# A hyperbolic graph attention layer: loads from the first x group on, centring by broadcast, chunks of 8, 8, 8, 4, 2, 2 and a sigmoid by exp

**Trace summary.** One profiled execution on the slowest core, in us unless ns is written; L12 is line 12 of the kernel. 1 busy time (PEld: TensorE's weight loads), 2 busy tenths in 40 slices (PEclk: granted clock), 3 DMA queues, 4 the chain that ended last, 5 costly groups with the idle time before them and its releaser, 6 DMA issues.

```text
span 197.3 us, 2614 instructions
## 1 busy us (share of the span) xinstructions
PE 146.5 (74%) x733; PEld 82.9 (42%) x746; DVE 145.0 (74%) x578; ACT 84.9 (43%) x298; POOL 46.1 (23%) x83
## 2 busy tenths in 40 slices
PE   0268780019999999999999999999999645898000
PEld 0158770009556554464444464444463313344000
DVE  0999999868665777428969828969757686987762
ACT  2043579106930000116592107592246960575470
POOL 2399970001523222322333322320000000000000
PEclk9999998555599999999999999999999999999655
DMA  5799999999999999999999999999999999900101
GB/s 171 254 196 212 213 214 215 214 213 213 214 213 213 213 214 213 213 213 214 213 213 213 222 256 212 213 213 213 224 252 213 213 213 223 241 21 0 53 0 60
DMA packets 11090, 38.08 MB, mean 193 GB/s; under 512 B 1472, under 2 KB 1856, under 8 KB 11072
## 3 DMA queue, kind: packets, MB, share of 16 engines
q0 software_dynamic: 9216, 33.56, 85.0%
q1 hardware_dynamic: 1856, 4.33, 6.2%
HBM read 69.34 MB, written 2.10 MB: 362 GB/s over the span
## 4 chain that ended last, share of the span: by engine, by line
PE 58%; DVE 28%; ACT 8%; DMA 2%; issue 2%; DVEq 0%; ACTq 0%
PE acc L971 49%; DVE z L560 6%; PE spare L959 5%; PE Z L489 4%; DVE masks L553 3%; DVE masks L580 2%; DMA xs<-in_x_dram 2%; DVE masks L715 2%; DVE y L346 2%; DVE masks L546 2%; DVE sqH L611 2%; DVE xs L328 1%; ACT L475 1%; ACT E L448 1%; ACT y L467 1%
## 5 line engine op out<-in xcount | busy, mean ns | idle before, releaser
L971 PE MATMUL acc<-masks,split 128*128 128x512 bf16 x499 | 114.4, 383 | 8.2 <-DVE masks L715 7.4
L971 PEld LDWEIGHTS acc<-masks,split 128*128 128x128 f16 x512 | 50.2, 100 | 66.7 <-DVE masks L715 10.4
L715 DVE TENSOR_SCALAR masks<-raw,w_bf 128x1024 bf16<-128x1024 bf16 (+1 forms) x160 | 59.6, 428 | 24.9 <-PE acc L971 24.9
L503 POOL DMA_DIRECT2D raw<-in_adj_t_dram x64 | 36.9, 578 | 82.6 <-DVE masks L715 74.6
L440 ACT ACTIVATE accS<-acc,hmean 128x512 f32<-128x512 f32 (+1 forms) x10 | 5.5, 599 | 25.1 <-PE acc L971 25.1
L444 ACT ACTIVATE E<-Z,s_rden 128x128 f32<-128x128 f32 x32 | 8.8, 380 | 17.3 <-DVE s_rden L336 17.3
L448 ACT ACTIVATE E<-y 128x127 f32<-128x127 f32 x44 | 13.0, 296 | 5.7 <-DVE y L346 5.7
L959 PEld LDWEIGHTS spare<-c_gr,H 128*128 128x128 f32 x64 | 11.7, 253 | 1.7 <-issue 0.3
L950 PE MATMUL misc<-ident,masks 128*1 128x128 f32 x1 | 0.4, 372 | 14.4 <-DVE masks L677 14.4
L560 DVE TENSOR_SCALAR z<-xs,masks 128x128 f32<-128x128 f32 x32 | 10.9, 423 | 0.1
L959 PE MATMUL spare<-c_gr,H 128*128 128x1 f32 x64 | 10.6, 281 | 0.0
(11 more groups left out here) (132 smaller groups left out, 133.2 us busy)
## 6 DMA issues: line engine op xcount, KB each, us to landing
raw<-in_adj_t_dram POOLq DMA_DIRECT2D x64, 512.0 KB, 25.8
xs<-in_x_dram SPq DMA_DIRECT2D x4, 512.0 KB, 5.3
out_dram<-xs SPq DMA_DIRECT2D x3, 512.0 KB, 7.8
out_dram<-xs SPq DMA_DIRECT2D x1, 256.0 KB, 2.0
out_dram<-xs SPq DMA_DIRECT2D x2, 128.0 KB, 2.0
wa<-in_w_att_dram SPq DMA_DIRECT2D x1, 64.0 KB, 4.4
masks<-in_w_gcn_dram SPq DMA_DIRECT2D x1, 63.0 KB
masks<-in_a_dram SPq DMA_DIRECT2D x1, 0.5 KB, 4.7
```

Source lines behind the costliest of these rows:

```text
L503: eng.dma_start(raw[:, tile % SLOTS, :], adj_t[tile]).then_inc(raw_in[tile % SLOTS], 16)
L715: ins = eng.tensor_scalar(out=mask[:, tile % MASKS, h, j, :], in0=rawv[:, s, h, j, :], scalar1=0.0, scalar2=w_bf[:, b:b + 1], op0=ALU.is_g ...
L971: ins = nc.tensor.matmul(banks[h], part[:, b, :], m, start=(part is hi and b == 0), stop=(part is lo and b == NB - 1))
```

**Starting point.**

| what | value |
|---|---|
| time, median of 3 runs | 199.17 us (199.0 to 200.37) |
| the profiled execution's own time | 199.33 us |
| its span | 197.3 us |
| TensorE (PE) busy | 146.5 us, 74% |
| VectorE (DVE) busy | 145.0 us, 74% |
| ScalarE (ACT) busy | 84.9 us, 43% |
| GpSimd (POOL) busy | 46.1 us, 23% |
| VectorE busy from 47 to 182 us | 98.7 us of 135 |
| TensorE waiting for masks from 140 to 182 us | 7.4 us in 5 waits, the longest 3.5 us |
| last accumulation ends | 180.6 us |
| DMA busy share from 12 to 170 us | 1.06, at 210 to 234 GB/s |
| granted TensorE clock, 32 to 47 us / from 72 us to 182 us | 0.50 to 0.57 / 1.00 |

**Reference program.**

```python
h = jnp.maximum(_layernorm(x, axis=-1), 0.0)
# inside the layer, with c = 1
logx = logmap0(x, c)
Wx = logx[:, 1:] @ W_gcn
tmp = jnp.concatenate([jnp.zeros((N, 1), x.dtype), Wx], axis=1)
fun7 = proj(expmap0(tmp, c), c)
h = logmap0(fun7, c) @ W_att
e = h @ a_att[:F_] + (h @ a_att[F_:]).T
att = softmax(jnp.where(adj > 0, e, MASK_FILL), axis=1)
emb = proj(jax.nn.elu(att @ h), c)
out = expmap0(jax.nn.sigmoid(logmap0(emb, c)), c)
x = x + out
```

**Change tried.**

- Loads: GpSimd starts to load adj when the first of four groups of x has arrived, not the third; the other x groups are issued after the small weights. Stores wait until the last mask is made, then go out in chunk order, one for each chunk.
- Preparation: x minus its mean is one broadcast subtraction for four blocks instead of one instruction a block with the clipping in it; the clipping moves into ScalarE's copy after the transpose (Copy becomes Relu). The squares' sums, before a GpSimd product and a VectorE reduction, are one VectorE instruction a block. The first twelve mean products are no longer ahead of the first accumulation: all stand inside the first chunk's loop.
- Chunks: 8, 8, 8, 4, 2, 2 blocks instead of 8, 8, 8, 4, 4. A tile still has 512 KB; it is cut into 2, 4 or 8 pieces by source block, with 1024, 512 or 256 columns. Eight mask buffers instead of four.
- Tails: the steps of the tails of the last four chunks are interleaved with each other on VectorE (AFTER_TILE) and ScalarE (SCALAR_ORDER); each chunk has its own semaphores.
- Sigmoid: 1 / (1 + exp(-f y)): exp on ScalarE, plus one and reciprocal on VectorE. It was ScalarE's Sigmoid.

The diff, cut to its core:

```diff
-HT = TILE // 2
-WIDE_B, SLIM_B = 8, 4
-WIDE_N, SLIM_N = 3, 2
-CHUNKS = WIDE_N + SLIM_N
-WT = NB // 2
-ST = NB // 4
-TILES = WIDE_N * WT + SLIM_N * ST
+CHUNK = [8, 8, 8, 4, 2, 2]
+CHUNKS = len(CHUNK)
+FIRST = [sum(CHUNK[:c]) for c in range(CHUNKS)]
+PER = [TILE // (P * n) for n in CHUNK]
+COUNT = [NB // j for j in PER]
+TILE0 = [sum(COUNT[:c]) for c in range(CHUNKS)]
+TILES = sum(COUNT)
+OFFSET = [0, 0, 0, 8, 0, 2]
+ROOM = 12
+WIDE_N = 3
+WT = 16
 SLOTS = 20
-MASKS = 4
-MEAN_EARLY = 12
-UNITS = 2 * WIDE_N + SLIM_N
+MASKS = 8
+UNITS = 8
+SLIM_B = 4
...
-WIDE_STAGES = {5: [0], 6: [1], 8: [2], 9: [3], 10: [4], 13: [5], 14: [6], 15: [7, 8]}
-SLIM_STAGES = [
-    {2: [0], 3: [1], 4: [2, 3, 4], 6: [5], 7: [6, 7, 8]},
-    {1: [0], 2: [1], 3: [2], 4: [3], 5: [4], 6: [5], 7: [6, 7]}]
+STAGES = range(10)
+PHASES = range(9)
+WIDE_TAIL = {5: [0], 6: [1], 8: [2], 9: [3], 10: [4], 12: [5], 13: [6], 14: [7], 15: [8, 9]}
+AFTER_TILE = {(c, k): [(c - 1, stage) for stage in stages] for c in (1, 2) for k, stages in WIDE_TAIL.items()}
+AFTER_TILE |= {
+    (3, 1): [(2, 0)], (3, 2): [(2, 1)], (3, 3): [(2, 2)], (3, 4): [(2, 3), (2, 4)], (3, 6): [(2, 5)],
+    (3, 7): [(2, 6)],
+    (4, 0): [(2, 7), (3, 0), (3, 1)], (4, 1): [(2, 8), (2, 9), (3, 2)], (4, 2): [(3, 3), (3, 4)],
+    (4, 3): [(3, 5), (4, 0)],
+    (5, 0): [(4, 1), (3, 6)], (5, 1): [(4, 2), (3, 7), (4, 3), (4, 4)], (5, 2): [(3, 8), (3, 9), (4, 5)],
+    (5, 3): [(4, 6), (4, 7), (4, 8), (4, 9)] + [(5, stage) for stage in STAGES]}
+SCALAR_ORDER = [(c, phase) for c in range(3) for phase in PHASES]
+SCALAR_ORDER += [(3, 0), (3, 1), (3, 2), (3, 3), (3, 4), (3, 5), (4, 0), (3, 6), (4, 1), (3, 7), (4, 2), (3, 8),
+                 (4, 3), (4, 4), (4, 5), (4, 6), (4, 7), (5, 0), (4, 8)]
+SCALAR_ORDER += [(5, phase) for phase in range(1, 9)]
...
+        sums = [acc[c % 2][:, :, :].rearrange("p h i -> p (h i)") for c in range(WIDE_N)]
+        sums += [acc[1][:, 0, :], acc[1][:, 1, 0:2 * P], acc[0][:, 0, 0:2 * P]]
...
-            load_x(1)
             eng.dma_start(wa[:, :], w_att).then_inc(att_in, 16)
             eng.dma_start(a2s[:, :], a2).then_inc(att_in, 16)
-            load_x(2)
             eng.wait_ge(zero_done, 1)
             eng.dma_start(wg[1:P, 1:P], w_gcn).then_inc(gcn_in, 16)
-            load_x(3)
-            def store(chunk, first, blocks, step="o1"):
-                eng.wait_ge(tail_dve, NV * chunk + V[step])
-                B = slice(first, first + blocks)
+            for g in range(1, XG):
+                load_x(g)
+            eng.wait_ge(masked, TILES)
+            for c in range(CHUNKS):
+                eng.wait_ge(tail_dve[c], V["o1"])
+                B = slice(FIRST[c], FIRST[c] + CHUNK[c])
                 eng.dma_start(out_blocks[:, B, :], xs[:, B, :]).then_inc(stored, 16)
-            for c in range(WIDE_N):
-                store(c, c * WIDE_B, WIDE_B)
-            for c in range(SLIM_N - 1):
-                store(WIDE_N + c, WIDE_N * WIDE_B + c * SLIM_B, SLIM_B)
-            for h in range(2):
-                store(CHUNKS - 1, NB - SLIM_B + h * SLIM_B // 2, SLIM_B // 2, step=f"o{h}")
-            eng.wait_ge(stored, 16 * (CHUNKS + 1))
+            eng.wait_ge(stored, 16 * CHUNKS)
...
             if 4 in stages:
-                eng.wait_ge(tail_act, ab + A["ln_w"])
+                eng.wait_ge(ta, ab + A["ln_w"])
                 own("ryn")
-                step(eng.scalar_tensor_tensor(out=s["f"], in0=s["acosh"], scalar=1.0 / HALF_ROOT,
-                                              in1=s["ryn"], op0=ALU.mult, op1=ALU.mult),
-                     2 if lean else 1)
-                if not lean:
-                    own("f")
-                    for b in range(n):
-                        ins = eng.tensor_scalar(out=y[:, b, :], in0=y[:, b, :], scalar1=s["f"][:, b:b + 1],
-                                                scalar2=None, op0=ALU.mult)
-                    step(ins)
+                step(eng.scalar_tensor_tensor(out=s["f"], in0=s["acosh"], scalar=-1.0 / HALF_ROOT,
+                                              in1=s["ryn"], op0=ALU.mult, op1=ALU.mult))
             if 5 in stages:
-                for h, blocks in enumerate(halves_of):
-                    eng.wait_ge(tail_act, ab + A[f"sig{h}"])
-                    if h == 1 or not lean:
-                        square_sums(sig, "ssq", blocks)
-                eng.wait_ge(tail_act, ab + A["ssq0"])
+                eng.wait_ge(ta, ab + A["ex"])
+                step(eng.tensor_scalar(out=yo, in0=yo, scalar1=1.0, scalar2=None, op0=ALU.add))
+                own("one_x")
+                step(eng.reciprocal(sigo, yo))
+                own("sig")
+                square_sums(sigo, "ssq", halves_of[1] if lean else range(n))
...
+            if 5 in phases:
+                eng.wait_ge(td, vb + V["f"])
+                for b in range(n):
+                    ins = eng.activation(yo[:, b, :], yo[:, b, :], ACT.Exp, scale=s["f"][:, b:b + 1])
+                step(ins, 1 if lean else 2)
+            if 6 in phases and lean:
+                eng.wait_ge(td, vb + V["sig"])
+                step(square_sums(sigo, "ssq", halves_of[0]))
...
-            eng.wait_ge(x_in[2], 16)
-            for u in range(QN):
-                load(2 * u)
-                load(2 * u + 1)
-                B = slice(u * QB, (u + 1) * QB)
-                eng.wait_ge(z_done, u + 1)
-                eng.tensor_tensor(sqz[:, B, :], z[:, B, :], z[:, B, :], op=ALU.mult).then_inc(sqz_done, 1)
-            for tile in range(2 * QN, SLOTS):
+            eng.wait_ge(x_in[0], 16)
+            for tile in range(2):
                 load(tile)
             eng.wait_ge(wT_mm, 1)
...
             eng.memset(wa[0:1, 0:1], 1.0).then_inc(const_done, 1)
+            for tile in range(2, SLOTS):
+                load(tile)
...
-                for b in range(g * GB, (g + 1) * GB):
-                    ins = eng.tensor_scalar(out=z[:, b, :], in0=xs[:, b, :], scalar1=c["mean"][:, b:b + 1], scalar2=0.0,
-                                            op0=ALU.subtract, op1=ALU.max)
-                    if b % QB == QB - 1:
-                        ins.then_inc(z_done, 1)
+                for u in (2 * g, 2 * g + 1):
+                    B = slice(u * QB, (u + 1) * QB)
+                    eng.tensor_tensor(z[:, B, :], xs[:, B, :], c["mean"][:, B].to_broadcast([P, QB, D]),
+                                      op=ALU.subtract).then_inc(z_done, 1)
...
-            for g in range(XG):
-                G = slice(g * GB, (g + 1) * GB)
-                eng.wait_ge(sqz_done, 2 * g + 2)
-                step(eng.tensor_reduce(out=c["zq"][:, G], in_=sqz[:, G, 1:D], axis=AX.X, op=ALU.add))
+            eng.wait_ge(z_done, QN)
+            for b in range(NB):
+                ins = eng.scalar_tensor_tensor(out=junk[:, b, 1:D], in0=z[:, b, 1:D], scalar=0.0, in1=z[:, b, 1:D],
+                                               op0=ALU.max, op1=ALU.mult, accum_out=c["zq"][:, b:b + 1])
+            step(ins)
...
-                               ACT.Copy).then_inc(zT_done, 1)
+                               ACT.Relu).then_inc(zT_done, 1)
...
-            def mask_tile(tile, source_blocks):
-                s = tile % SLOTS
-                eng.wait_ge(raw_in[s], 16 * (tile // SLOTS + 1))
+            def mask_tile(c_i, k):
+                tile = TILE0[c_i] + k
+                eng.wait_ge(raw_in[tile % SLOTS], 16 * (tile // SLOTS + 1))
                 if tile >= MASKS:
                     eng.wait_ge(mm_done, tile - MASKS + 1)
-                if len(source_blocks) == 2:
-                    parts = [(slice(0, 2), j, b) for j, b in enumerate(source_blocks)]
-                else:
-                    parts = [(i // 2, i % 2, b) for i, b in enumerate(source_blocks)]
-                for h, j, b in parts:
-                    ins = eng.tensor_scalar(out=mask[:, tile % MASKS, h, j, :], in0=rawv[:, s, h, j, :],
+                for j in range(PER[c_i]):
+                    b = k * PER[c_i] + j
+                    ins = eng.tensor_scalar(out=by_block(masks, tile % MASKS, c_i)[:, j, :],
+                                            in0=by_block(raw, tile % SLOTS, c_i)[:, j, :],
                                             scalar1=0.0, scalar2=w_bf[:, b:b + 1], op0=ALU.is_gt, op1=ALU.mult)
                 ins.then_inc(masked, 1)
...
+            for c_i in range(1, CHUNKS):
+                for k in range(COUNT[c_i]):
+                    mask_tile(c_i, k)
+                    for of, stage in AFTER_TILE.get((c_i, k), []):
+                        tail_vector(eng, [stage], CHUNK[of], FIRST[of], OFFSET[of], main[of], lean=of < CHUNKS - 1)
...
-            mean_products(0, MEAN_EARLY)
-            eng.wait_ge(wide_done, 1)
...
+            def part_products(c_i, k, part, j):
+                width = CHUNK[c_i] * P
+                b = k * PER[c_i] + j
+                m = by_block(masks, (TILE0[c_i] + k) % MASKS, c_i)[:, j, :]
```

(182 more changed lines are left out.)

177 lines of the change are left out of this document (72 added, 105 removed).

**Outcome.** Slower: a run takes 10.3% more time than it did.

The changed kernel takes 219.85 us (219.09 to 221.0, four runs) against 199.1 us before on the same chip. The ratio is 1.103, with a 95% interval of 1.096 to 1.111: it is slower by a tenth.

A forecast was written before the change was run, and what follows sets the result against it. TensorE bounded the middle, and VectorE, nearly saturated, was to become the limit. Gains of 6 us from TensorE ending earlier and 3.5 us at the end, about 10 us, gave 189 us, range 183 to 196.

The forecast's parts named there:

- nearly saturated: Middle: VectorE gets 131 us of work, becomes the limit, and from 43 us ends its masks near 174 us.
- Eight mask buffers absorb its long reciprocals: Middle: eight mask buffers were to cover VectorE's long reciprocals; TensorE would end some 6 us earlier than before.
- Centring by broadcast: Preparation: eight broadcast subtractions, estimated 0.6 us each, replace 10.9 us of centring and save 6 us.
- VectorE's sums of squares: Preparation: VectorE's own squares, near 0.22 us a block, cost about 7 us against 4.6 us of reductions.
- Masks started: End of preparation: net of its terms, masks start about 4 us earlier.
- The first accumulation started: Preparation: it no longer waits behind twelve mean products (5 us at the low clock), which slow the first chunk instead.
- Reciprocals: Middle: the sigmoid by exp adds VectorE reciprocals, about 6 ns an element, or 25 us over 4,096 elements.
- masks of 256 columns: Last four blocks: at an estimated 0.21 us each, their masks take 13.4 us instead of 9.
- The last tail: End: the final tail falls from 16.6 to about 13 us; half the blocks halve the big steps, saving 2.5 us.
- two table loads of 1.28 us go: End: two table loads of 1.28 us each disappear from the final tail.
- a reciprocal adds 1.7 us: End: a reciprocal of 256 elements adds 1.7 us to the final tail.
- The prediction's rival: Last 40 us: reciprocals and three chunks' tails pile up on VectorE; TensorE waits 12 us more; about 203 us; slower: 0.10.

**Why the prediction was wrong.**

The forecast was 189 us, 10 us less than before; the changed kernel took 219.85 us, 20.7 us more.

**The main cause.** In the last eight blocks VectorE became the limit, for two reasons of nearly the same size. The sigmoid's division is now done by VectorE reciprocals (26.5 us in all, 11.7 us of them between the third chunk's sums and the last): with that division moved to ScalarE the kernel took 208.09 us instead of 219.85 (1.043 instead of 1.103 times the kernel before on the same chip). The last four blocks are made as 2 and 2, with narrow masks and one more tail ahead of the last masks: with chunks of 4 and 4, and the tails' steps in their old places, it took 209.32 us (1.047). With both undone it took 197.29 us, 1.3% less than before (interval 0.7 to 1.9%).

**The step that failed.** The prediction said that VectorE would have 131 us of work from 43 us on, would be "nearly saturated", and so would end its masks near 174 us. The amount was right: the windows of the changed kernel from its first mask to the third chunk's sums, and from there to the last mask, show 79.6 and 51.5 us of VectorE work, 131.1 us together.

```profile
42.97:139.70 96.73, 94.69 (x470) 49.24 (x480) 79.59 (x231) 31.90 (x132) 35.91 (x44) 0.97 1.06 214
139.70:197.80 58.10, 36.72 (x203) 21.90 (x204) 51.50 (x204) 20.92 (x91) 0.00 (x0) 0.84 0.53 106
```

The end was wrong by 24 us: the last mask came at 197.8 us, because the sum took work that must be done late as if it could be done early. VectorE was idle for 17.1 us in the first window and for 6.6 us in the second. In the first, TensorE was busy nearly all the time, and VectorE waited for a free mask buffer and for the product that begins a tail:

```profile
DVE masks L748 <- PE acc L989: 7.1, 7, 1.2
DVE s_rden L377 <- PE Z L530: 6.9, 2, 6.2
```

A chunk's tail cannot start before its sums are complete, and by the program masks run at most eight tiles ahead. So the reciprocals of the third to fifth chunk, 11.7 us, fell into the stretch where TensorE needed a mask every 1.8 us and none were in stock.

**"Eight mask buffers absorb its long reciprocals": wrong at the end.** They did in the middle: between the first accumulation and the third chunk's sums TensorE waited only 0.2 us for masks, with two reciprocals of 6.55 us on VectorE. Later there was no stock, and TensorE stood for 7.13 us behind the third reciprocal and the steps around it; with the division on ScalarE it waited 1.99 us at the same place.

**The terms of the prediction.** Centring by broadcast saved 5.7 us (5.2 instead of 10.9; forecast 6), and VectorE's sums of squares took 6.8 us (forecast 7). Masks started 3.3 us earlier (forecast about 4). The first accumulation started 5.8 us earlier, but with all mean products now inside the first chunk that chunk took 3.0 us longer, and only 2.4 us were left at the third chunk's sums. Reciprocals (26.5 us, forecast 25) and masks of 256 columns (13.2 us, forecast 13.4) were sized rightly.

**The last tail: forecast 13 us, measured 16.0 us, before 16.6.** The sum for it was: two table loads of 1.28 us go, two blocks instead of four save 2.5 us, a reciprocal adds 1.7 us. Smaller blocks did help: with the division on ScalarE in both, the last tail took 14.81 us with two blocks and 18.20 us with four. The term that failed is the sigmoid's: the sum had it shorter by the two table loads, less the reciprocal, and it came out longer. The chain of waits of the changed kernel shows what stands in the place of the table loads (start us, us, what):

```profile
201.46 0.63 ACT accS L483 x2
...
202.91 0.58 DVE xs L369 x2
203.48 0.09 DVE s_rden L377
...
207.39 0.21 ACT s_acosh L504
...
208.55 0.31 DVE y L425
208.88 1.77 DVE y L427
...
211.49 0.21 ACT s_ln L516
```

The chain of the kernel before, where the first table load begins at 187.33 us, as soon as s_acosh is done:

```profile
188.62 0.72 ACT y L471 x2
...
190.66 0.21 ACT s_ln L477
```

From the end of s_acosh (207.60 us) to the next logarithm (211.49) the changed kernel needs 3.9 us for two blocks: exp, an addition and a reciprocal (2.1 us together), and the sums of squares. Before it was 3.3 us for four blocks, both table loads included. The forecast for the end had the reciprocal, and not the other steps. Besides, VectorE first finishes the fifth chunk's tail, until 203.5 us, before it takes the first step of the sixth.

**The way to the other side was named.** The prediction's rival was that reciprocals and pending tails pile up on VectorE and TensorE waits 12 us more for masks, with 203 us. That is what happened, with 12.2 us more waiting for masks (19.6 against 7.4 us). But the rival counted only the waits, and the last eight blocks took 23.1 us more. TensorE also was busy longer there (40.3 against 31.0 us), mainly because its clock fell, to a mean of 0.87 and 0.79 in the two stretches against 1.00 before: the matmuls of one tile took 1.9 us at the full clock, in pieces of 512 or of 256 columns, and up to 3.6 us at the lower one.

**Stores held to the end cost nothing that shows in the trace.** The last store is issued at 214.1 us and the span ends 3.3 us later; before, it was issued at 193.8 us and the span ended 3.5 us later. No run changed the stores alone.

**What to carry to other kernels.**

Write the ledger of an engine by stretches, cut where work becomes possible (here: when a chunk's sums are complete), and add new work to the stretch in which it must run; a sum over the whole span hides the stretch that overflows. Where chunks get smaller to shorten the last tail, the small steps of a tail hardly shrink (a last tail of two blocks took 14.8 us, one of four 18.2 us, with the same division), so each extra chunk puts almost a whole tail in front of the last masks. Before a division goes to the busiest engine, ask whether a less busy one can do it without a change of its function table: here exp(-ln(1 + x)) cost two instructions of 1.06 us on ScalarE instead of 7.2 us on VectorE for eight blocks, and that kernel's trace has a single table load, at its start.

**What the runs showed of the hardware.**

- A reciprocal on VectorE takes 1.75, 3.35 and 6.55 us for 256, 512 and 1,024 elements in each partition, 6.25 ns an element between the last two; Ln or Exp on ScalarE takes 1.06 us for 1,024. The page "ScalarE: Activation LUTs" of the Trainium skill (section "What it computes") advises VectorE's reciprocal, because ScalarE's own has accuracy issues. Here 1 / (1 + x) as exp(-ln(1 + x)) on ScalarE took 2.1 us for 1,024 elements, against 7.2 us for the addition and the reciprocal on VectorE.
- Masks cost 206, 278 and 427 ns of busy time for 256, 512 and 1,024 columns (13.2 us / 64, 8.9 / 32, 41.0 / 96), so a quarter of the columns costs about half. The page "VectorE: DVE Perf Modes" of the Trainium skill (section on the TRN2 errata) states a fixed extra cost for each instruction, which many small tiles pay many times. The trace agrees: from 256 to 1,024 columns the cost rises by 0.29 ns a column, which leaves about 130 ns an instruction (an estimate from these three numbers).
- A table load on the old chain of waits took 1.28 us, from 187.33 to 188.61 us, and the sigmoid began 0.01 us after it. The page "ScalarE: Activation LUTs" of the Trainium skill (section "What ACT_TABLE_LOAD costs") counts a drain of about 1.38 us on top; the trace has none there: the load began 0.03 us after the step ahead of it ended. So a switch was worth half of what the page gives.
- After TensorE's wait of 7.13 us its matmuls on 512 columns took 425 ns instead of 227 ns (granted clock 0.55 instead of 1.00). The last sixteen on 256 columns took 3.61 us at a granted clock of 0.50, after a wait of 3.69 us, against 1.93 us at 1.00, after a wait of 1.59 us, in the kernel with the division on ScalarE. These are the two clock levels, 1.2 and 2.4 GHz; the page "TensorE: Matmul & The Clock Gate" of the Trainium skill (section "What's actually happening") states them and that the lower one follows idleness, and the trace agrees. A TensorE starved by another engine was thus also slower when its masks did come.
